# Rebuilding the prologue of a four-stage graph network: bias row from transposed row sums, first lead in halves, degrees later

### Which function is being tuned?

```python
# block 1, per batch (x: 1024 x 128, adj: 1024 x 1024)
h = relu(adj @ (x @ Wg0 + bg0))
h = relu(adj @ (h @ Wg1 + bg1))
for p in range(1, 5):                     # windows of p rows, the last row of each replaced
    h[:, p-1::p] = lstm_last(Wih[p-1], Whh[p-1], bih[p-1], bhh[p-1], windows(h, p))
x = layernorm(x + h)
# block 3
A = adj + I
deg = A.sum(0) + A.sum(1) - diag(A);  dinv = rsqrt(deg)
agg = (A * dinv[:, None] * dinv[None, :]) @ features
```

### What was edited?

It computes `B0` as row sums of `adj`, spread over partitions by transposes of a broadcast column and scaled by a column of `bg0`, in place of 48 matmuls. The column sums move from ScalarE passes over PSUM in the prologue to 16 passes over `ATh` and `ATl` in the units 0 to 7 of batch 0; degrees and `dinv` go to GpSimd in batch 0, `dinv_row` to its end. The adjacency blocks use 4 PSUM banks in place of 8. `x[0]` is loaded after the fourth block of `adj` and split on GpSimd. The lead of batch 0 moves from the second block into the prologue, in halves of 512 columns, with transposes of LSTM weights and with the second half of the adjacency transposes between its matmuls. The load and split of batch 1's input stay where they are, at the start of the second block.

```diff
         dinv_row = sb(root, "dinv_row", [P, T])
+        rsum, dsum, deg = (sb(root, n, [P, NT]) for n in ("rsum", "dsum", "deg"))
+        csum = sb(root, "csum", [P, 2, NT])
         graph = ExitStack()
...
+        lead = ExitStack()
+        F0h, F0l = (sb(lead, n, [P, T], F32R) for n in ("F0h", "F0l"))
+        R0, Z0 = (sb(lead, n, [P, T]) for n in ("R0", "Z0"))
+        HN = sb(lead, "HN", [P, TPAD])
+        XSh, XSl = (sb(lead, n, [P, TPAD], F32R) for n in ("XSh", "XSl"))
...
-                for n in range(NT):
+                for n in range(4):
                     sp.dma_start(NAT[:, n, :], adj[n * P:(n + 1) * P, :]).then_inc(adj_in[n], 16)
-                    if n == 3:
-                        sp.dma_start(bg0_rows[:, :], row(bg0).broadcast_to([P, D])).then_inc(bg0_in, 16)
+                sp.dma_start(XL[:, :, :], x[0].rearrange("(t p) d -> p t d", p=P)).then_inc(x0_in, 16)
+                for n in range(4, NT):
+                    sp.dma_start(NAT[:, n, :], adj[n * P:(n + 1) * P, :]).then_inc(adj_in[n], 16)
+                for n, w in enumerate((Wg0, Wg1)):
+                    sp.dma_start(M[:, n, :], w).then_inc(wg_in, 16)
                 sp.dma_start(WIs[:, :, :], Wih.rearrange("s (g p) d -> p (s g) d", p=P)).then_inc(lw_in, 16)
                 sp.dma_start(WHs[:, :, :], Whh[1:SKIPS].rearrange("s (g p) d -> p (s g) d", p=P)).then_inc(lw_in, 16)
-                for n, w in enumerate((Wg0, Wg1, w1_loop, w1_neigh, w2_loop, w2_neigh)):
-                    sp.dma_start(M[:, n, :], w).then_inc(mats_in, 16)
+                for n, w in enumerate((w1_loop, w1_neigh, w2_loop, w2_neigh)):
+                    sp.dma_start(M[:, 2 + n, :], w).then_inc(mats_in, 16)
...
-                sp.dma_start(XL[:, :, :], x[0].rearrange("(t p) d -> p t d", p=P)).then_inc(x0_in, 16)
...
-                for h in range(2):
-                    for n in range(NT * h, NT * h + NT):
-                        act.wait_ge(adj_t, n + 1)
-                        st, _ = adj_block(n)
-                        nc.scalar.activation(ATh[:, st, h * HALF:(h + 1) * HALF], PS[:, n % 8, :], ACT.Copy).then_inc(adj_hi, 1)
-                        if n:
-                            act.wait_ge(col_sum, n)
-                        nc.scalar.activation(ajunk[:, :], PS[:, n % 8, :], ACT.Copy, accum_out=csum[:, st, h:h + 1]).then_inc(col_sum, 1)
-                act.wait_ge(col_sum, 2 * NT)
...
+                nc.scalar.preload_act_table(ACT.Sigmoid)
+
+                def adj_high(n):
+                    act.wait_ge(adj_t, n + 1)
+                    st, h = adj_block(n)
+                    nc.scalar.activation(ATh[:, st, halves[h]], PS[:, n % 4, :], ACT.Copy).then_inc(adj_hi, 1)
+
+                def bias_row(h):
+                    act.wait_ge(row_t, h + 1)
+                    act.wait_ge(cols_ok, 3)
+                    nc.scalar.activation(B0[:, halves[h]], PS[:, PROW + h, :], ACT.Copy, scale=col(C_BG0)).then_inc(b0_ok, 1)
+
...
+                for n in range(2 * NT):
+                    adj_high(n)
+                bias_row(0)
+                product_high(0)
+                relu_first(0)
+                bias_row(1)
+                product_high(1)
+                nodes_high(0)
+                weights_high(0)
+                relu_first(1)
+                weights_high(1)
+                nodes_high(1)
+                for n in (2, 3):
+                    weights_high(n)
+                relu_second(0)
+                for n in (4, 5, 6):
+                    weights_high(n)
+                relu_second(1)
...
+                pool.wait_ge(x0_in, 16)
+                nc.gpsimd.tensor_copy(N0h[:, :, :], XL[:, :, :]).then_inc(x0_hi, 1)
+                pool.wait_ge(x0_hi, 1)
+                nc.gpsimd.tensor_tensor(N0l[:, :, :], XL[:, :, :], N0h[:, :, :].bitcast(F32), ALU.subtract).then_inc(x0_lo, 1)
+                pool.wait_ge(bg1_ok, 2)
+                pool.dma_start(bg1r[1:2, :].bitcast(F32), bg1lo[:, :].bitcast(F32)).then_inc(moved, 16)
+                pool.wait_ge(moved, 16)
...
+                def row_total(n):
+                    dve.wait_ge(adj_in[n], 16)
+                    nc.vector.tensor_reduce(rsum[:, n:n + 1], NAT[:, n, :], AX_X, ALU.add).then_inc(row_sum, 1)
...
+                def biased(h):
+                    dve.wait_ge(wg0_pe, h + 1)
+                    dve.wait_ge(b0_ok, h + 1)
+                    nc.vector.tensor_tensor(Z0[:, halves[h]], PS[:, PL + h, :], B0[:, halves[h]], ALU.add).then_inc(z0_ok, 1)
...
+                def inputs(h):
+                    dve.wait_ge(hn_ok, h + 1)
+                    nc.vector.tensor_copy(XSh[:, halves[h]], HN[:, halves[h]]).then_inc(xs_hi, 1)
+                    dve.wait_ge(xs_hi, h + 1)
+                    done(nc.vector.tensor_tensor(XSl[:, halves[h]], HN[:, halves[h]], XSh[:, halves[h]].bitcast(F32), ALU.subtract))
...
+                dve.wait_ge(vec_in, 16 * 11)
+                nc.vector.tensor_tensor(lb[:, :], lb[:, :], lb2[:, :], ALU.add).then_inc(lb_ok, 1)
+                for n in range(4):
+                    row_total(n)
+                for n in range(NT):
+                    adj_low(n)
+                dve.wait_ge(vec_t, 1)
+                nc.vector.tensor_copy(cols[:, 0:NROWS], PS[:, W_BANK, 0:NROWS]).then_inc(cols_ok, 1)
+                nc.vector.tensor_copy(col(C_BG0), PS[:, W_BANK, NROWS:NROWS + 1]).then_inc(cols_ok, 1)
+                nc.vector.tensor_copy(cols[:, C_LSTM:C_LSTM + 16], PS[:, W_BANK, 16:32]).then_inc(cols_ok, 1)
+                for n in range(3):
+                    adj_low(NT + 2 * n)
+                    adj_low(NT + 2 * n + 1)
+                    row_total(4 + n)
+                adj_low(2 * NT - 2)
+                adj_low(2 * NT - 1)
+                row_total(7)
+                dve.wait_ge(wg_in, 32)
+                done(nc.vector.tensor_copy(Wg0h[:, :], M[:, 0, :]))
+                nc.vector.tensor_tensor(Wg0l[:, :], M[:, 0, :], Wg0h[:, :].bitcast(F32), ALU.subtract).then_inc(wg_ok, 1)
+                product_low(0)
+                biased(0)
+                product_low(1)
+                nodes_low(0)
+                biased(1)
+                weights_low(0)
+                weights_low(1)
+                nodes_low(1)
+                for n in (2, 3):
+                    weights_low(n)
...
+                inputs(0)
+                for n in (4, 5, 6):
+                    weights_low(n)
...
+                inputs(1)
...
+                def row_totals(h):
+                    pe.wait_ge(row_sum, 4 * h + 4)
+                    transposes(PROW + h, [rsum[:, t:t + 1].broadcast_to([P, P]) for t in range(4 * h, 4 * h + 4)]).then_inc(row_t, 1)
+
...
-                pe.wait_ge(bg0_ok, 2)
-
-                def bg0_adj(h):
-                    hs = slice(h * HALF, (h + 1) * HALF)
-                    for st in range(NT):
-                        mm = passes(PS[:, 2 + h, :], bg0h[:, :], bg0l[:, :], ATh[:, st, hs], ATl[:, st, hs], st == 0, st == NT - 1)
-                    return mm
-                bg0_adj(0)
...
+                for n in range(NT):
+                    adj_transposes(n)
+                pe.wait_ge(lb_ok, 1)
+                pe.wait_ge(vec_in, 16 * 11)
+                nc.tensor.transpose(PS[:, W_BANK, 0:NROWS + 1], vecs[0:NROWS + 1, :], ident[0:NROWS + 1, 0:NROWS + 1])
+                nc.tensor.transpose(PS[:, W_BANK, 16:32], lb[:, :], ident[0:16, 0:16]).then_inc(vec_t, 1)
+                row_totals(0)
+                pe.wait_ge(x0_lo, 1)
+                for st in range(NT):
+                    adj_transposes(NT + st)
+                    mm = adj_half(PL, N0h, N0l, 0, sources=[st])
+                mm.then_inc(ax_pe, 1)
+                for st in range(NT):
+                    if st == 5:
+                        first_product(0)
+                    if st == 6:
+                        pe.wait_ge(cols_ok, 3)
+                        row_totals(1)
+                    pe.wait_ge(adj_lo, NT + st + 1)
+                    mm = adj_half(PL, N0h, N0l, 1, sources=[st])
+                mm.then_inc(ax_pe, 1)
+                pe.wait_ge(moved, 16)
+                second_product(0)
+                first_product(1)
+                weights(0)
+                weights(1)
+                pe.wait_ge(n0_lo, 1)
+                adj_half(PHN, N0h, N0l, 0, sources=range(4))
+                second_product(1)
+                adj_half(PHN, N0h, N0l, 1, sources=range(4))
+                pe.wait_ge(b0_ok, 2)
+                weights(2)
+                weights(3)
+                pe.wait_ge(n0_lo, 2)
+                adj_half(PHN, N0h, N0l, 0, sources=range(4, NT)).then_inc(aa_pe, 1)
+                weights(4)
+                weights(5)
+                weights(6)
...
-                for h in range(2):
-                    adj_half(PL, N0h, N0l, h)
-                pe.wait_ge(lw_lo, NI + NH)
-                pe.wait_ge(diagonals, NT)
-                for h in range(2):
```

(185 more changed lines are left out.)

69 lines of the change are left out of this document (17 added, 52 removed).

### What did one profiled run look like?

The page is one execution under the profiler, slowest core; times in us unless marked ns, Lnnn a source line. Parts: engine busy times, 40 slices in busy tenths (PEclk is TensorE's granted clock), DMA queues, the critical chain, the costliest instruction groups (busy, mean ns, idle before and its releaser), DMA issues. The chain is left out here.

```text
span 1307.4 us, 16501 instructions
## 1 busy us (share of the span) xinstructions
PE 1103.0 (84%) x5950; PEld 931.4 (71%) x5950; DVE 733.8 (56%) x1609; ACT 518.7 (40%) x907; POOL 356.8 (27%) x321
## 2 busy tenths in 40 slices
PE   4868899999999999999999799749978469877655
PEld 3656778878878878788788687637853358867655
DVE  6424564573564654744745644146545399978753
ACT  6114343343333333433434432114425456656544
POOL 0010100130121121301300301126008258867763
PEclk8979999999999999999999899969998579878877
DMA  6100000010010010010100000011003300000002
GB/s 230 32 17 1 17 1 1 1 48 0 16 32 0 16 32 0 16 32 0 64 1 16 17 1 17 17 48 49 17 0 129 128 1 2 1 17 17 17 18 63
DMA packets 34824, 36.95 MB, mean 28 GB/s; under 512 B 1324, under 2 KB 29144, under 8 KB 34776
## 3 DMA queue, kind: packets, MB, share of 16 engines
q1 hardware_dynamic: 34690, 36.31, 8.5%
q10 hardware_dynamic: 86, 0.02, 0.0%
HBM read 27.94 MB, written 8.39 MB: 28 GB/s over the span
## 5 line engine op out<-in xcount | busy, mean ns | idle before, releaser
L702 ACT ACTIVATE gate<-PS,cols 128x256 f32<-128x256 f32 (+2 forms) x312 | 155.2, 565 | 206.5 <-PE PS L92 195.4
L1623 PE MATMUL PS<-wh,v 128*128 128x129 f32 x1024 | 137.2, 299 | 42.4 <-DVE xr L1542 42.4
L1623 PEld LDWEIGHTS PS<-wh,v 128*128 128x128 f32 x1024 | 134.2, 215 | 43.9 <-issue 39.6
L1466 POOL TENSOR_TENSOR v<-v,PENT 128x1024 f32<-128x1024 f32 x64 | 135.2, 2134 | 46.1 <-DVE v L1525 46.0
L90 PE MATMUL PS<-XSh,WIh 128*128 128x256 f32 (+2 forms) x312 | 116.0, 372 | 17.0 <-DVE XSl L747 13.5
L90 PE MATMUL PS<-ATh,N0h 128*128 128x512 f32 x320 | 126.4, 395 | 3.0 <-DVE N0l L784 2.4
L92 PE MATMUL PS<-ATh,N0l 128*128 128x512 f32 x320 | 125.4, 392 | 0.0
L91 PE MATMUL PS<-ATl,N0h 128*128 128x512 f32 x320 | 125.4, 392 | 0.0
L757 DVE TENSOR_TENSOR IG<-gate 128x256 f32<-128x256 f32 (+2 forms) x48 | 24.0, 499 | 170.9 <-ACT gate L702 170.9
L90 PE MATMUL PS<-ATh,N1h 128*128 128x512 f32 x256 | 106.4, 416 | 12.7 <-DVE N1l L784 12.7
L497 POOL TENSOR_SCALAR VE<-MV 128x8 f32<-128x8 f32 x16 | 6.2, 386 | 389.7 <-DVE MV L439 389.7
(11 more groups left out here) (241 smaller groups left out, 2394.1 us busy)
## 6 DMA issues: line engine op xcount, KB each, us to landing
NAT<-in_adj_dram SPq DMA_DIRECT2D x8, 512.0 KB, 7.3
XL<-in_x_dram SPq DMA_DIRECT2D x8, 512.0 KB, 3.9
XN<-in_x_dram SPq DMA_DIRECT2D x8, 512.0 KB, 3.6
x_dram<-Z SPq DMA_DIRECT2D x8, 512.0 KB, 3.0
XA<-x_dram SPq DMA_DIRECT2D x8, 512.0 KB, 3.2
out_dram<-xo SPq DMA_DIRECT2D x8, 512.0 KB, 3.2
XL<-x_dram SPq DMA_DIRECT2D x4, 512.0 KB, 3.2
XL<-in_adj_dram SPq DMA_DIRECT2D x4, 512.0 KB, 3.2
```

The lines of the kernel that those rows point to most:

```text
L702: nc.scalar.activation(gates[g][:, 0:n], PS[:, g, 0:n], ACT.Tanh if g == GATE_G else ACT.Sigmoid, bias=col(C_LSTM + 4 * (p - 1) + g)).then ...
L1466: nc.gpsimd.tensor_tensor(V[j][:, :], V[j][:, :], PENT[:, j, :], ALU.add).then_inc(m_ok.sem, 1)
L1623: mm = nc.tensor.matmul(att(t), V[j][:, t * P:(t + 1) * P], WH[b % NW][:, j, :], start=(j == 0 and t % 3 == 0), stop=(j == NT - 1), skip_g ...
```

### How fast was the old version?

| what | value |
|---|---|
| time, median of 3 runs | 1311.65 us |
| the profiled execution's own time | 1309.19 us |
| its span | 1307.4 us |
| busy in the span: PE, DVE, ACT, POOL | 84%, 56%, 40%, 27% |
| granted TensorE clock, mean | 0.926 |
| PE busy, 20 to 30 us (clock 0.77) | 1.39 us |
| PE busy, 30 to 60 us | 28.55 us |
| PE busy, 60 to 70 us (clock 0.65) | 3.65 us |
| PE busy, 70 to 90 us | 16.45 us |
| one of 24 matmuls of a half product with `adj` at full clock, start to start | 0.23 us |
| DMA issue to landing, `XL` | 4.8 us |

### What did the forecast say?

The prediction took the first LSTM matmul, behind a 94 us prologue that nothing overlaps, to set the whole time. It comes 32 us earlier less 19 given back in batch 0, so 13 us earlier: 1298 us, range 1284 to 1308.

### Did it help?

New time over old: 0.986, so faster.

The changed kernel takes 1294.52 us (median of 4 runs, 1293.36 to 1295.08) against 1311.52 us before (4 runs): 17.0 us less, a ratio of 0.986 with a 95% interval of 0.983 to 0.989. The spans of the two profiled executions differ by 15.2 us (1307.4 and 1292.2).

The account below looks back on a forecast made before the run.

Parts of the forecast that it names:

- The step from profile to time: First 94 us, before the first LSTM matmul: whatever makes that matmul earlier shortens the whole time, unless batch 0 gives it back.
- The prologue's size: Prologue: VectorE's adjacency stage to 31 us, then TensorE's work; first LSTM matmul near 62 us, about 32 us earlier.
- The forecast's worst case: Prologue gains only 20 us, as VectorE's chain through 4 banks delays every split, and batch 0 loses 22: 1314 us.
- The late input: Start of second block: batch 1's input load and GpSimd split are no longer hidden; TensorE stalls about 7 us.
- The column totals: ScalarE in batch 0: 2.7 us more per unit, whole behind units 1, 2 and 6; about 10 us in all.
- The late degree row: Given back in batch 0: the late degree row adds 2 us.
- the three terms: Given back in batch 0: late input about 7 us, column totals about 10, late degree row 2; together 19.

### Why was the prediction right?

The step from profile to time held: the first LSTM matmul of batch 0 was said to set when everything behind it starts, and to come 32 us earlier, and batch 0 to give 19 back. It came 35.1 us earlier (93.94 to 58.84 us) and batch 0 gave 19.3 back. That leaves 15.8 us at the start of batch 1 in the traces, and the spans of the two profiled executions differ by 15.2. The median time fell by 17.0 us (1311.5 to 1294.5), where 13 were forecast.

- **Main cause.** The prologue reaches the first LSTM matmul 35.1 us earlier, and two parts of the change share that. Replacing the 48 matmuls of the bias row by spread row sums is worth 14.3 us of it: with the matmuls and the load that they need put back alone the kernel took 1309.6 us. Running batch 0's lead in halves inside the prologue is worth 20.4 us of it: with the lead put back alone, behind the prologue and in whole rows, the first LSTM matmul came 20.4 us later, and the kernel took 1308.0 us. Its time grew by less, 13.5 us, mainly because the old lead also hides the load of the next input again. Together the two parts make 34.7 us, if they add up; no run undid both at once. The new prologue's bound is TensorE, busy 33.6 of the 34 us from 20 to 54 us at a granted clock of 0.99; the old one left it waiting between whole-row steps at a clock of 0.65 from 60 to 70 us.
- **The prologue's size.** The forecast let VectorE hold the adjacency stage until 31 us and added 30 us from there on: 17 for 72 matmuls, 10 for small products and transposes, 3 for waits. VectorE's work did end at 31.5 us, but it didn't hold TensorE, which last waited for a split of `adj` at 15.9 us; so the time was right, but not the reading that TensorE's part begins only then. Nine of the 72 matmuls had already run by 31.5 us, because only the last blocks of that product need the last splits. From 31.5 to 58.8 us it was 27.3 us: 15.1 for the other 63 matmuls, 7.4 for small products and transposes, and 4.9 for waits, nearly all of it at the hand-over to the second block. The forecast's worst case, that a chain through 4 PSUM banks delays every split, did not come: between the splits VectorE waited 1.6 us, from 19.6 to 22.8 us. No run changed the number of banks alone.
- **The late input.** A stall of about 7 us was forecast because batch 1's input is loaded when the second block starts and the old lead no longer hides it. TensorE waited 5.4 us for the split of that input, and unit 1 began 7.5 us later than before, counted from the first LSTM matmul. With the input loaded in the prologue the wait was gone, unit 1 began 5.9 us sooner, and the kernel took 1287.1 us, 7.4 less. The cause is right; the size is right for the kernel's time, and the stall itself was 1.6 us shorter than forecast. The 1.6 us that unit 1 stays behind go, by the trace of that run, with TensorE's lower clock: 12 matmuls from the first LSTM matmul on start some 0.43 us apart, where 7 did before.
- **The column totals.** About 10 us were forecast: 2.7 us each behind units 1, 2 and 6, and some 2 elsewhere. These three stretches grew by 2.2 us each, as the order of ScalarE's work said. Without the totals they fell by 1.7, 2.2 and 2.2 us, the kernel took 1288.4 us, 6.1 less, and its trace was 8.1 us shorter over batch 0. So the term was 2 to 4 us too large. Part of that is the price: the accumulator read was taken as 0.34 us, from passes over PSUM, and over the rows in SBUF it took 0.19; besides, the instructions overlap by some 0.3 us. Two passes with their reads hold up the gate by 2.2 us and not by 2.7.
- **The late degree row.** 2 us were forecast and none were lost. Its copy (VectorE, 1.2 us at 154.1) ends 0.4 us before the next gate product, which waits for ScalarE; unit 10 to batch 1 took 4.24 us against 4.25. This step failed: the forecast gave the row a price without a reason, and did not ask what VectorE waits for next.
- **What was missing.** The late input and the totals were 14.1 of the 19.3 us: with both taken away the kernel took 1280.0 us, and batch 0 still 5.2 us longer than before. The trace of that run puts them beside two things, which no run took away alone. TensorE stays longer at the lower clock ahead of unit 1, a stretch that is 1.5 us longer than before, and between units 4 and 5, where it is 2.0 us (last section). And GpSimd's split of batch 2's input, which now follows the degrees, meets VectorE in unit 8 in place of unit 7, which goes with 2.0 us from unit 7 to unit 10. That the sum came out at 19 all the same is chance: the three terms were 5 us too large together (19 against 14.1), and these 5.2 us were left out.

### What carries over to other kernels?

When a lead-in that nothing overlaps gets shorter, look for what it was hiding: here a 512 KB load with the split behind it cost 7.4 us only because the work in front of it had gone, and issuing the load some 36 us earlier (at 23.2 and not 59.0 us) gave them back. Work that is moved out of a prologue to an engine with much idle time is free only where that engine waits right behind it: the column totals cost 2.2 us in each of three units of ScalarE, which is busy for 41% of the span. Read the idle time in front of the next instruction in its order, not the engine's share. The product of a matrix with a constant row is its row sum, scaled: here four transposes a half did what 24 matmuls had done. TensorE bounds the stage, so with the matmuls put back none of their time was hidden.

### What did the runs show of the hardware?

A VectorE cast that takes 0.29 us took 2.31 us in unit 8 of the changed kernel. GpSimd's timeline and VectorE's over the same time:

```profile
138.98 1.03 POOL L1054 CAST N0h<-XL 128x1024 fp32r<-128x1024 f32 x1
140.10 2.40 POOL L1056 TENSOR_TENSOR N0l<-XL,N0h 128x1024 fp32r<-128x1024 f32 x1
```

```profile
140.33 2.31 DVE L848 CAST HRh<-HS 128x256 fp32r<-128x256 f32 x1
...
147.64 0.29 DVE L848 CAST HRh<-HS 128x256 fp32r<-128x256 f32 x1
```

The cast starts inside GpSimd's subtraction and ends 0.14 us behind it (142.64 against 142.50): it is held up for the whole rest of the other instruction, not slowed by a share. The Trainium skill's page "SBUF — State Buffer", section "Who interferes with whom", says of the port pair that the two engines share, for VectorE modes that use two ports: "Whoever issues first gets the shared pair for the whole instruction". The trace agrees in that GpSimd started first (140.10 against 140.33) and VectorE's cast ended behind it; it doesn't show the ports themselves.

TensorE's clock fell behind waits for other engines, and stayed low for a different time in runs with the same wait. The first matmuls of unit 4, each with the wait in front of it, are these: before the change, after it, without the column totals, and with both costs taken away. Under each of the last two stands a matmul of unit 5.

```profile
127.96 0.65 PE L90 MATMUL PS<-XSh,WIh 128*128 128x342 f32 x1 [5.34 <-DVE XSl L747]
```

```profile
104.46 0.65 PE L92 MATMUL PS<-XSh,WIh 128*128 128x342 f32 x1 [8.11 <-DVE XSl L823]
```

```profile
100.80 0.65 PE L92 MATMUL PS<-XSh,WIh 128*128 128x342 f32 x1 [5.35 <-DVE XSl L823]
...
104.64 0.33 PE L93 MATMUL PS<-XSl,WIh 128*128 128x342 f32 x1
```

```profile
94.76 0.65 PE L92 MATMUL PS<-XSh,WIh 128*128 128x342 f32 x1 [5.36 <-DVE XSl L827]
...
98.78 0.49 PE L93 MATMUL PS<-XSl,WIh 128*128 128x342 f32 x1
```

From 100 to 110 us of the changed kernel the granted clock was 0.50, that is the lower of its two levels (1.2 GHz), and matmuls of 342 columns started 0.29 us apart; late in unit 5 it was 0.16. In the kernel before, unit 4 ran at the lower level too, but the clock was up again as the matmuls of unit 5 began. So a wait can be paid twice, once as idle time and once in the work behind it: unit 4 to unit 5 took 4.97 us before and 6.99 after. That the longer wait is the reason is not shown. Without the column totals the wait was 5.35 us again and the stretch 4.99; with both costs taken away the wait was 5.36 us, and the stretch 6.99, with the clock still low well into unit 5. What decides how long the clock stays low is open here.
